# The last four experts' rows go to a DRAM region of their own, and the other rows are read and summed while those experts run

### Which function is being tuned?

```python
x = hidden_states.reshape(1024, 256)
scores = softmax(x @ gate_w.T)
topk_w, topk_idx = top_k(scores, 6)             # 1024 tokens x 6
...
# buf: the chosen rows of x, by expert (64, 192 slots, 256)
g = einsum('ecd,efd->ecf', buf, w_gate)
u = einsum('ecd,efd->ecf', buf, w_up)
eo = einsum('ecf,edf->ecd', silu(g) * u, w_down)
gathered = eo[se, pos_c] * (sw * valid)[:, None]
y = zeros_like(x).at[st].add(gathered)          # six rows summed for each token
ffn = y + shared_swiglu(x)
out = x + s * silu(ffn)
```

### What does the change do?

The last two pairs (30 and 31, four experts) scatter to a new DRAM tensor, `late`. In both tensors each token now has a pitch of eight rows. `late` has room for four rows of a token, one for each of the four experts (the row's number is the expert's, put in with bit operations), and is filled with zeros like `parts`. In the last turn GpSimd no longer waits for landings. SyncE waits until the first seven turns are counted and pairs 28 and 29 have landed, reads `parts`, waits for pairs 30 and 31, and reads `late` (eight reads, 4.2 MB in all) into the space of the expert weights. TensorE adds the shared rows and two of the six rows as `parts` comes in, then three of the four late rows; VectorE adds the other four, then the fourth late row. The partial sums of a tile have a PSUM bank of their own.

```diff
@@ -56,8 +56,13 @@
 UNROLL = 4
 TURNS = PAIRS // UNROLL
 QUARTERS = 4
-BY_PE = TOPK - 2
+LATE_PAIRS = 2
+LATE = 2 * LATE_PAIRS
+BY_PE = 2
+LATE_BY_PE = LATE - 1
 FAR = 65536.0
+PITCH = 8
+TOKEN_BITS = (N - 1) * PITCH | int(FAR)
 STRUCK = -2.0
 
 
...
@@ -311,10 +320,12 @@
 
         GU1 = [(f, hf) for f in range(FST) for hf in range(NH)]
         slots = nc.dram_tensor("slots", (E * CAP, ROW), F32, kind="Internal").ap()
-        parts_d = nc.dram_tensor("parts", (TOPK * N, D), F32, kind="Internal").ap()
+        parts_d = nc.dram_tensor("parts", (PITCH * N, D), F32, kind="Internal").ap()
+        late_d = nc.dram_tensor("late", (PITCH * N, D), F32, kind="Internal").ap()
 
         slots_p = slots.rearrange("(q e s) r -> q e s r", e=2, s=CAP)
-        parts_t = parts_d.rearrange("(t p k) d -> p t k d", p=P, k=TOPK)
+        parts_t = parts_d.rearrange("(t p k) d -> p t k d", p=P, k=PITCH)[:, :, 0:TOPK]
+        late_t = late_d.rearrange("(t p k) d -> p t k d", p=P, k=PITCH)[:, :, 0:LATE]
         SCAT = NT * TOPK
         block = ctx.enter_context(nc.Block())
 
...
@@ -323,6 +334,10 @@
             with eng.Fori(0, TURNS - 1) as i:
                 body(i * UNROLL, i, False)
             body((TURNS - 1) * UNROLL, TURNS - 1, True)
+
+        def late_of(u, last):
+
+            return u - (UNROLL - LATE_PAIRS) if last and u >= UNROLL - LATE_PAIRS else None
 
         def slots_in(e, n):
 
...
@@ -376,9 +391,9 @@
             RP = E * CAP // P
             sp.dma_start(slots.rearrange("(p a b) r -> p a (b r)", p=P, b=2),
                          zeros[:].unsqueeze(1).broadcast_to((P, RP // 2, 2 * ROW))).then_inc(s_fill, 16)
-            PR = TOPK * N // P
-            sp.dma_start(parts_d.rearrange("(p a b) r -> p a (b r)", p=P, b=2),
-                         zeros[:, 0:2 * D].unsqueeze(1).broadcast_to((P, PR // 2, 2 * D))).then_inc(s_fill, 16)
+            for region, n in ((parts_d, TOPK), (late_d, LATE)):
+                sp.dma_start(region.rearrange("(p t k) d -> p t (k d)", p=P, k=PITCH)[:, :, 0:n * D],
+                             zeros[:, 0:2 * D].unsqueeze(1).broadcast_to((P, NT * n // 2, 2 * D))).then_inc(s_fill, 16)
             sp.dma_start(gatew[:], gate_d.rearrange("(c p) m -> p c m", p=P)).then_inc(s_gatew, 16)
 
             def load_weights(q, u):
...
@@ -396,6 +411,20 @@
                             sp.sem_inc(s_xe[b], 16)
 
                     by_size(sp, full[e], load)
+
+            def landed(pair, u):
+
+                for e in range(2):
+
+                    def wait(first, rest):
+                        sp.wait_ge(s_add[u][e], 16 * TURNS)
+                        sp.sem_inc(s_seen)
+                        if rest:
+                            sp.wait_ge(s_more[u][e], 16 * number)
+                            sp.sem_inc(s_seen)
+
+                    number = full_number(sp, pair, e)
+                    by_size(sp, number > 0, wait)
 
             for u in range(UNROLL):
                 load_weights(u, u)
...
@@ -428,10 +457,16 @@
 
             turns(sp, body)
 
-            sp.wait_ge(s_added, PAIRS + 4)
+            sp.wait_ge(s_added, PAIRS - UNROLL + 4)
+            for u in range(UNROLL - LATE_PAIRS):
+                landed(PAIRS - UNROLL + u, u)
             quarter = [slice(2 * i, 2 * i + 2) for i in range(QUARTERS)]
             for t in range(NT):
                 sp.dma_start(parts[:, t], parts_t[:, t]).then_inc(s_part[t], 16)
+            for u in range(UNROLL - LATE_PAIRS, UNROLL):
+                landed(PAIRS - UNROLL + u, u)
+            for t in range(NT):
+                sp.dma_start(late[:, t], late_t[:, t]).then_inc(s_late[t], 16)
             for i in range(QUARTERS):
                 sp.wait_ge(s_res, i + 1)
                 sp.dma_start(out_t[:, quarter[i]], x_sb[:, quarter[i]]).then_inc(s_out, 16)
...
@@ -486,7 +521,7 @@
             if not stage:
                 return
 
-            pool.wait_ge(s_fill, 32)
+            pool.wait_ge(s_fill, 48)
             for t in range(NT):
                 pool.wait_ge(s_rows, t + 1)
                 if t % TH == 0:
...
@@ -500,17 +535,18 @@
 
             pool.wait_ge(s_sizes, 1)
 
-            def put(e, pair, u):
+            def put(e, pair, u, in_late):
 
                 def rows_of(first, rest):
                     pool.wait_ge(s_ya, 2 * pair + (e + 3))
                     for j, m, s in ((0, first, s_add[u][e]), (1, rest, s_more[u][e])):
                         if m:
                             pool.sem_inc(s_go)
+                            out, top_row = (late_d, PITCH * N - 1) if in_late else (parts_d, PITCH * N - 1)
                             pool.indirect_dma_start(
-                                out=parts_d, in_=ye[0:m, u, e, j],
+                                out=out, in_=ye[0:m, u, e, j],
                                 out_offset=bass.IndirectOffsetOnAxis(ap=target[0:m, u, e, j:j + 1], axis=0),
-                                in_offset=None, bounds_check=TOPK * N - 1, oob_is_err=False
+                                in_offset=None, bounds_check=top_row, oob_is_err=False
                             ).then_inc(s, 16)
 
                 by_size(pool, full_number(pool, pair, e) > 0, rows_of)
...
@@ -533,11 +569,12 @@
             def body(q, turn, last):
                 for u in range(UNROLL):
                     for e in range(2):
-                        put(e, q + u, u)
-                    if u >= 2:
+                        put(e, q + u, u, late_of(u, last) is not None)
+                    if u >= 2 and not last:
                         landed(q + (u - 2), u - 2, turn + 1)
-                for u in (UNROLL - 2, UNROLL - 1):
-                    landed(q + u, u, turn + 1)
+                if not last:
+                    for u in (UNROLL - 2, UNROLL - 1):
+                        landed(q + u, u, turn + 1)
 
             pool.sem_inc(s_added, 4)
             turns(pool, body)
...
@@ -904,8 +941,14 @@
 
             for t in range(NT):
                 pe.wait_ge(s_part[t], 16)
+                if t == 6:
+                    pe.wait_ge(s_ya, 2 * PAIRS + 2)
                 for n, v in enumerate([shared[:, t]] + [parts[:, t, k] for k in range(BY_PE)]):
-                    mm = pe.matmul(ps[:, t // 2, t % 2 * D:(t % 2 + 1) * D], ident[:], v, start=n == 0, stop=n == BY_PE)
+                    pe.matmul(ps[:, t, 0:D], ident[:], v, start=n == 0, stop=False)
+            for t in range(NT):
+                pe.wait_ge(s_late[t], 16)
+                for k in range(LATE_BY_PE):
+                    mm = pe.matmul(ps[:, t, 0:D], ident[:], late[:, t, k], start=False, stop=k == LATE_BY_PE - 1)
                 mm.then_inc(s_sum, 1)
 
         @block.vector
...
@@ -1177,7 +1220,7 @@
                     dve.wait_ge(s_job, JOBS.index(("mixed", n - 2)) + 1)
                 dve.tensor_copy(vmix[:, n % 2].rearrange("p c d -> p (c d)"), ps[:, bank_of(j)]).then_inc(s_fd, 1)
 
-            def take_slots(u, uses, n, added, full):
+            def take_slots(u, uses, n, added, full, region=None):
                 b = u % 2
                 for e in (1, 0):
                     def take(first, rest):
...
@@ -1190,11 +1233,18 @@
                             dve.wait_ge(s_xe[u], 64 * uses)
                         if e == 1 and added is not None:
                             dve.wait_ge(s_added, added)
-                        for j, m in ((0, first), (1, rest)):
-                            if m:
-                                dve.tensor_scalar(target[0:m, u, e, j:j + 1], xe[0:m, u, e, j, D:D + 1], FAR, None,
-                                                  ALU.add)
-                                ins = dve.tensor_copy(weight[0:m, u, e, j:j + 1], xe[0:m, u, e, j, D + 1:D + 2])
+                        present = [(j, m) for j, m in ((0, first), (1, rest)) if m]
+                        for j, m in present:
+                            far = dve.tensor_scalar(target[0:m, u, e, j:j + 1], xe[0:m, u, e, j, D:D + 1], FAR, None,
+                                                    ALU.add)
+                            ins = dve.tensor_copy(weight[0:m, u, e, j:j + 1], xe[0:m, u, e, j, D + 1:D + 2])
+                        if region is not None:
+                            far.then_inc(s_far, 1)
+                            dve.wait_ge(s_far, 2 * region + (2 - e))
+                            for j, m in present:
+                                at = target[0:m, u, e, j:j + 1]
+                                ins = dve.tensor_scalar(at, at, TOKEN_BITS, 2 * region + e,
+                                                        ALU.bitwise_and, ALU.bitwise_or)
                         ins.then_inc(s_meta, 1)
 
                     by_size(dve, full[e], take)
...
@@ -1223,7 +1273,7 @@
                         by_size(dve, full[e], inners)
                     if u < UNROLL - 1 or not last:
                         take_slots((u + 1) % UNROLL, turn + ((u + 1) // UNROLL + 1), 2 * q + (2 * u + 4), q + (u + 2),
```

(21 more changed lines are left out.)

### What does the profiler show before the change?

How to read it: one execution, slowest core, us unless ns; L and a number is a source line. 1 busy time by engine, 2 the same in 40 slices (tenths; PEclk the granted TensorE clock), 3 DMA queues, 4 the chain that set the end, 5 groups by cost and what they waited for, 6 DMA issues and landing times.

```text
span 468.8 us, 9094 instructions
## 1 busy us (share of the span) xinstructions
PE 421.8 (90%) x2054; PEld 300.4 (64%) x2055; DVE 261.3 (56%) x678; ACT 147.2 (31%) x295; POOL 202.8 (43%) x213
## 2 busy tenths in 40 slices
PE   1999985989899989699989999999999999997195
PEld 1544322433477645445878988899889888895184
DVE  4999999999897697922103333234234313242044
ACT  1870011111114656321223433444344334343011
POOL 8999930001541207777712434252534343525000
PEclk9999999799999989899999999999999999999588
DMA  7999999100400102222236798899779957831491
GB/s 271 330 338 329 334 410 294 52 0 1 120 2 7 56 0 91 103 104 90 83 97 195 249 281 266 265 303 300 225 251 313 313 173 245 297 99 38 181 393 67
DMA packets 46428, 88.65 MB, mean 189 GB/s; under 512 B 6604, under 2 KB 24772, under 8 KB 46400
## 3 DMA queue, kind: packets, MB, share of 16 engines
q1 hardware_dynamic: 40400, 76.78, 51.3%
q0 software_dynamic: 5856, 11.54, 7.1%
q10 hardware_dynamic: 144, 0.01, 0.0%
HBM read 56.75 MB, written 35.73 MB: 197 GB/s over the span
## 4 chain that ended last, share of the span: by engine, by line
PE 67%; DVE 23%; issue 4%; DMA 2%; ACT 1%; POOLq 1%; ACTq 1%; POOL 0%; DVEq 0%
PE ps L878 19%; DVE W L982 11%; PE ps L896 8%; PE ps L897 7%; PE ps L751 5%; PE ps L830 5%; PE ps L908 4%; PE ps L727 4%; PE ps L790 3%; DVE R L981 3%; PE ps L851 2%; PE ps L807 2%; PE ps L761 2%; PE ps L843 1%; PE ps L836 1%
## 5 line engine op out<-in xcount | busy, mean ns | idle before, releaser
L510 POOL DMA_INDIRECT parts<-H,target x79 | 75.9, 961 | 121.4 <-ACT H L671 81.3
L878 PE MATMUL ps<-A,ring 128*112 128x128 f32 (+3 forms) x768 | 100.5, 287 | 1.8 <-ACT A L611 1.5
L878 PEld LDWEIGHTS ps<-A,ring 128*112 128x112 f32 (+1 forms) x768 | 95.7, 182 | 8.6 <-issue 5.7
L1217 DVE TENSOR_TENSOR H<-ps,L 64x128 f32<-64x128 f32 (+1 forms) x64 | 19.8, 309 | 115.8 <-ACT L L660 115.5
L496 POOL DMA_INDIRECT slots<-R,addr_u x48 | 47.9, 998 | 32.1 <-issue 31.8
L474 POOL TENSOR_SCALAR R<-ident_b,lut_p 128x128 bf16<-128x128 bf16 x48 | 55.7, 1178 | 0.1
L982 DVE SCALAR_TENSOR_TENSOR W<-R,lut,W 128x1024 f32<-128x1024 bf16 (+1 forms) x45 | 53.7, 1194 | 0.0
L671 ACT ACTIVATE H<-ps,weight 128x256 f32<-128x256 f32 (+1 forms) x79 | 35.7, 471 | 55.1 <-PE ps L897 53.5
L727 PE MATMUL ps<-xT,W 128*128 128x512 f32 (+1 forms) x96 | 44.3, 617 | 8.7 <-DVE H L950 7.1
L896 PE MATMUL ps<-ring,L 112*128 112x256 f32 (+1 forms) x158 | 48.6, 388 | 0.6 <-DVE L L1220 0.6
L897 PE MATMUL ps<-ring,H 128*128 128x256 f32 (+1 forms) x158 | 47.1, 379 | 0.0
(11 more groups left out here) (159 smaller groups left out, 542.9 us busy)
## 6 DMA issues: line engine op xcount, KB each, us to landing
ring<-in_wgu SPq DMA_DIRECT2D x32, 704.0 KB, 4.6
slots<-zeros SPq DMA_DIRECT2D x1, 12384.0 KB, 48.6
A<-slots SPq DMA_DIRECT2D x64, 129.0 KB, 3.1
ring<-in_wda SPq DMA_DIRECT2D x32, 224.0 KB, 4.7
parts<-zeros SPq DMA_DIRECT2D x1, 6144.0 KB, 61.5
R<-parts SPq DMA_DIRECT2D x8, 768.0 KB, 9.0
ring<-in_wdc SPq DMA_DIRECT2D x32, 128.0 KB, 5.4
parts<-H,target POOLq DMA_INDIRECT x79, 4.8
```

What stands on the lines that cost most here:

```text
L510: pool.indirect_dma_start(out=parts_d, in_=ye[0:m, u, e, j], out_offset=bass.IndirectOffsetOnAxis(ap=target[0:m, u, e, j:j + 1], axis=0), ...
L878: mm = pe.matmul(out, rgu[u][:, e, c, lo:lo + m], xeT[:, b, e, c, 0:n], start=c == 0, stop=c == DC - 1)
```

### How long did it take before?

| what | value |
|---|---|
| time, median of 3 runs | 472.66 us (470.38 to 473.89) |
| the profiled execution | 470.51 us, span 468.8 us |
| TensorE busy in the span | 421.8 us (90%) |
| VectorE, ScalarE, GpSimd busy | 261.3, 147.2 and 202.8 us |
| reads of `parts` | 8 of 768 KB, median 9.0 us from issue to landing |
| fill of `parts` with zeros | one of 6144 KB, 61.5 us from issue to landing |
| scatters to `parts` | 79 in all, median 4.8 us from issue to landing |

### Did it help?

The edit saved 0.67% of the run time.

The changed kernel takes 467.92 us (median of 20 runs) beside 470.88 us for the kernel before: a ratio of 0.9933, 95% interval 0.9919 to 0.9946, or 3 us. The profiled execution took 467.82 us with a span of 466.1 us. (The before of this comparison is 20 runs; the three runs shown ahead of the prediction had a median of 472.66.)

The account below looks back on a forecast made before the run. The prediction took a serial tail as the bound: GpSimd's landing waits, then TensorE's adds. Reads to 456 us, 1.3 us of adds and 5.4 us gave 462 to 463, 6 to 7 us less; forecast 466 us, range 462 to 470.5.

Parts of the forecast that it names:

- a gain of 6 to 7 us in the sum: Whole kernel: last late tile at 456 us, then 1.3 us of adds and 5.4 us more, ending at 462 to 463.
- the likeliest class: Whole kernel: faster by over 1%, chance 0.71, against 0.24 for within 1% and 0.05 for slower.
- The first read starts near 428 us: SyncE's 6.3 MB read starts when pair 29's scatters have landed, near 428 us instead of 439.10.
- The bound before: Serial tail after the last scatter's issue at 433.46 us: GpSimd's landing waits to 439.10, then TensorE's 20.15 us of adds.
- The last scatters land at 438 to 443: End of the last turn: last scatters land at 438 to 443 us beside the reads; the early read mostly hides that wait.
- Reads run at 422 to 426 GB/s from 431: Early and late reads: 10.5 MB need about 25 us, so data flows from about 431 to 456 us.
- The end is the last late tile at 456: Kernel's end: TensorE keeps up with 1.3 us of transfer per late tile; 1.3 us adds and 5.4 us follow the last.
- VectorE needs 2.8 us per quarter: VectorE's adds at the end: four steps of 0.70 us per quarter, slightly more than the transfer.
- TensorE loses no time to its clock: TensorE's late adds: 1.3 us per tile at full clock; before, half clock in the first two tiles lost about 2.5 us.
- The longer fill costs nothing: Zero fill of the late region: 4.2 MB, 10 us, falls where queues carried nothing from 90 to 110 us.
- The way to the other side: Last turn: scatters starve behind reads, late reads begin after 450 us, TensorE starts at half clock; about 477 us.

### Why was the prediction only partly right?

**The main cause.** The change made the kernel 3 us faster (0.9933, 0.9919 to 0.9946), and a gain of about that size is to be had without its regions: with only the wait for the last turn's landings moved from GpSimd to SyncE, the kernel took 466.56 us beside 470.59 (0.9899, 0.9862 to 0.9936). A landing is the arrival of a scatter's rows in DRAM. GpSimd did the waits for them in a row behind its scatters, each with register loads and branches, and was through with the last one 5.64 us after the last scatter's issue. With the wait on SyncE the last scatter landed 2.28 us after its issue, SyncE stood at the last wait by then, and it read 2.39 us after the issue. The overlap of the early read with the last two pairs does shorten the end a lot, but about all of that goes into the second region that makes it possible.

The accounts of four kernels, in us, from one trace of each. "Wait on SyncE" is the kernel before with that one move; "no overlap" is the changed kernel with its first read held back until all four pairs had landed (474.84 us beside 470.90).

| kernel | last scatter issued to first read | first read to end of span | sum |
|---|---|---|---|
| before | 5.64 | 29.70 | 35.34 |
| before, wait on SyncE | 2.39 | 30.65 | 33.04 |
| changed, no overlap | 2.39 | 36.55 | 38.94 |
| changed | -7.04 | 38.72 | 31.68 |

The overlap is worth 7.3 us by these traces (38.94 to 31.68) and 6.9 us by the times (474.84 to 467.92). The second region, with its 4.2 MB, its pitch of eight rows and its sums in two stages, costs 5.9 us by the traces (33.04 to 38.94) and 8.3 us by the times (466.56 to 474.84). The two nearly cancel. How the region's cost splits between the bytes, the pitch and the sums in two stages no run shows. Much of the difference between 5.9 and 8.3 lies in which execution was traced: 467.91 us where the median was 466.56, and 472.93 where it was 474.84. For the same reason the traces give the moved wait 2.6 us (spans of 468.8 and 466.2) where the times give it 4.0. By the traces the whole change is 1.4 us better than the moved wait alone, by the times 1.4 us worse, with intervals that overlap; which of the two is the faster stays open. What the accounts leave out differs too: the last scatter was issued at 432.26 to 434.76 us in the traces of the changed kernel and of the four built from it, which send the same instructions to GpSimd up to there, so a difference of 1 or 2 us in where a trace's last turn lies says nothing of the change.

Point by point:

- *The time was forecast as 466 us, from 462 to 470.5; a gain of 6 to 7 us in the sum.* The time of 467.92 lies inside, but the gain was 3 us, and the likeliest class was not met: the chance of 0.71 stood on faster by over 1%, and the kernel became 0.7% faster. The sum itself came to a span of 462 to 463 us, and the span was 466.1. That the range holds the time is luck: it is owed to a margin on top of the sum, for which no step was named.
- *The first read starts near 428 us.* Right: 427.38.
- *The bound before is GpSimd's walk through its waits, then TensorE.* Right as a reading. What was missing was to price it: the walk was told as part of the tail, and not seen as the part that a mere change of engine takes away (4.0 us by the times).
- *The last scatters land at 438 to 443 and the late reads hide behind the early one.* Right: the last late scatter landed 6.35 us after its issue, at 440.77, and the first late rows were there when TensorE had done the early ones (449.35). The next ones came only just in time: VectorE waited 0.61 and 0.22 us for the first two quarters' late rows.
- *Reads run at 422 to 426 GB/s from 431, so that 10.5 MB end at 456.* This is the first of two terms that were mis-sized. The rate held later (409 to 422 from 435 to 455) and not at the start: 317 GB/s from 430 to 435, and 1.90 MB read in the first 8 us for the 2.69 MB of the kernel before. About 0.9 us of that goes with the pitch of eight rows alone (2.30 MB with pitch and fill added to the kernel before) and 1.0 us with the scatters beside the read. By the prediction's rate the 6.3 MB of early rows end at 445.9; the last early tile reached TensorE at 447.95, 2.0 us later, and all bytes were in at about 457.5.
- *The end is the last late tile at 456, then 1.3 us of adds and 5.4 us of steps and store.* This is the step that failed in its mechanism. It took the late bytes for the pace. With only two of the four late rows read, each of them added twice, the time fell by 1.1 us, within the intervals (466.80 us, 0.9927). What ended the kernel was a queue of work that could start only when the early rows were through: TensorE's 24 adds of late rows from 449.35 to 459.87, and beside them VectorE's four quarters, three steps of 2.85 us from 452.21 to 460.75. The 5.4 us behind it was right (460.75 to 466.1). The last sum was reckoned at 457.3 and began at 460.75, 3.4 us later: 2.0 us because the early rows came later, and 1.4 us because 11.4 us of work stood behind them, more than the transfer of the late rows and the last tile's adds.
- *VectorE needs 2.8 us per quarter, by four steps of 0.70.* The number held and its reason did not. With one of the four steps left out, in a kernel with one late add of four, it was still 2.81 us, since VectorE stood 0.79 us waiting for ScalarE's step of the same quarter. With the next quarter's sum put ahead of that wait, sums followed each other by 1.9 us. The sum of the prediction named the 2.8 us and then left them out, which is 0.9 of the 1.4 us above: TensorE's last add ended at 459.87 and VectorE's last sum began at 460.75.
- *TensorE loses no time to its clock.* Right: the granted clock was 1.00 in every window from 425 to 460. With the overlap taken away it was 0.50 to 0.52 from 435 to 445, half speed; TensorE had been busy for 0.49 us between 430 and 435 and was idle from there to 439.18.
- *The longer fill costs nothing.* Right: the kernel before with fill and pitch took 470.86 us beside 470.90. The pitch, of which the prediction says nothing, did slow the first reads, as said above.
- *The way to the other side, scatters that starve behind the reads.* They were slowed, not starved: the last one took 6.35 us to land, and 2.28 us where no read ran beside it. By the Trainium skill ("DMA: Bandwidth & Descriptors", Queues, rings and completion order) each DMA engine takes turns between its queues, a packet at a time. The trace agrees so far as it can: the scatters went through in the middle of the reads, in 6.35 us, long before those were done.

### What carries over to other kernels?

When the chain that ended last shows an engine's sequencer (register loads, branches, issue) between the last piece of data work and the next, price first what it would be to let an idle engine do these waits: here that was one move, and it brought about as much as the whole change with its overlap. When a read is split so that a part can start early, sum up the work that can begin only behind the early part, engine by engine and in program order, and take the latest end among those and the arrival of the last byte; and take the rate of the early read from a stretch in which it shares the queues in the same way and has the same row pitch, not from one where it runs alone. Where one engine waits for another within each step of a loop, taking work off the waiting engine may fill nothing but its wait: here the step stayed at 2.81 us for 2.85 until the order was changed, and then became 1.9.

### What did the runs show that was not expected?

With the same landings waited for by SyncE, with the same register loads and branches, the next read was issued 0.11 us behind the last landing (433.16 + 2.28 to 435.55); on GpSimd the chain had no landing left in it, and the read came 5.64 us after the issue. A scatter of up to 128 rows landed in 2.28 us on quiet queues and in 6.35 us beside a read stream. The read stream was slower as well, but not through the scatters alone: in its first 8 us it moved 2.7 MB from rows that lie packed, 2.3 MB from rows at a pitch of eight with six used and no scatter beside it, and 1.9 MB with that pitch and the scatters. The slow start with the pitch did not show in the time of a kernel whose end TensorE's adds pace. Why the pitch slows only the start of the read stays open.
